# Two-layer conditioned block on one core: the opening's loads, bias rows, first normalisations and embeddings in a new arrangement

## The diff under test

The weights are laid out on the host so that a load has long rows, and the loads come in another order. The conditioning values and the first biases come in one load, issued by ScalarE, and `ada_b` for shift and scale comes as one row that a matmul with ones adds to the embedding. The first silu moves to GpSimd. Blocks 0 and 1 are centred and scaled by VectorE (`centre_scale`), then two tiles are divided and shifted by VectorE (`over_std_shift_head`), and two are divided by ScalarE (`over_std_tail`) and shifted by GpSimd (`add_shift_tail`). VectorE makes the rounded parts of the first layer's weights. The second layer's shift and scale embeddings are formed ahead of block 0's first product, whose first two parts are interleaved. The steady steps stay as they were.

```diff
+            def load_weights(w, src, h, loaded):
+                dst = weight_half(w, h)
+                sp.dma_start(dst, src[:, h * HALF:(h + 1) * HALF].rearrange("p (k n) -> p k n", n=D)
+                             ).then_inc(loaded[h], 16)
             for j in range(2):
                 half = slice(2 * j * D, (2 * j + 2) * D)
                 sp.dma_start(X[:, half], x[:, half]).then_inc(s_x0[j], 16)
-            sp.dma_start(ct[:], condT.rearrange("(k p) b -> p k b", p=P)).then_inc(s_cond, 16)
-            load_ada(0, D, 2 * D, ada_w, s_ada[0])
-            load_ada(0, 0, D, ada_w, s_ada0)
-            sp.dma_start(adab[:, 0, 0:2 * D], ada_b[:, 0:2 * D].broadcast_to([P, 2 * D])).then_inc(s_adab[0], 16)
+            load_ada(0, 1, 2, ada_w, s_ada[0])
+            load_ada(0, 0, 1, ada_w, s_ada0)
+            load_weights(w1[0], ssm_bwd_w1, 0, s_w1l[0])
             load_x(1, 1)
-            for h, w in enumerate((ssm_w1, bwd_w1)):
-                sp.dma_start(weight_half(w1[0], h), w.rearrange("(k p) n -> p k n", p=P)).then_inc(s_w1l[0][h], 16)
-            for h, w in enumerate((ssm_w2, bwd_w2)):
-                sp.dma_start(weight_half(w2[0], h), w.rearrange("(k p) n -> p k n", p=P)).then_inc(s_w2l[0][h], 16)
-            sp.dma_start(b1s[:], b1).then_inc(s_bias, 16)
+            load_ada(1, 0, 2, ffada_w, s_ada[1])
+            load_weights(w1[0], ssm_bwd_w1, 1, s_w1l[0])
+            for h in range(2):
+                load_weights(w2[0], ssm_bwd_w2, h, s_w2l[0])
+            load_ada(0, 2, 3, ada_w, s_adag[0])
+            load_ada(1, 2, 3, ffada_w, s_adag[1])
             load_x(2, 0)
-            sp.dma_start(mask8[:], mask).then_inc(s_maskl, 16)
-            load_ada(1, 0, 2 * D, ffada_w, s_ada[1])
-            load_ada(0, 2 * D, 3 * D, ada_w, s_adag[0])
-            load_ada(1, 2 * D, 3 * D, ffada_w, s_adag[1])
-            sp.dma_start(adab[:, 1, :], ffada_b.broadcast_to([P, 3 * D])).then_inc(s_adab[1], 16)
+            sp.dma_start(adab[:, 1, :], ffada_b.broadcast_to([P, 3 * D])).then_inc(s_adab, 16)
             sp.dma_start(adab[:, 0, 2 * D:], ada_b[:, 2 * D:].broadcast_to([P, D])).then_inc(s_adabg, 16)
             sp.dma_start(b2s[:], b2.broadcast_to([P, 3, D])).then_inc(s_b2, 16)
+            sp.dma_start(mask8[:], mask).then_inc(s_maskl, 16)
             sp.wait_ge(s_x[1], 16)
...
+            def add_shift_tail(b):
+                part = norm[:, HEAD * D:NT * D].rearrange("p (t d) -> p t d", d=D)
+                pool.wait_ge(s_shift, 1)
+                pool.wait_ge(s_over, b + 1)
+                nc.gpsimd.tensor_tensor(part, part, shift[0][:].unsqueeze(1).broadcast_to([P, NT - HEAD, D]),
+                                        ALU.add).then_inc(s_norm, 1)
+            pool.wait_ge(s_tanh, 1)
+            nc.gpsimd.tensor_scalar(th[:], th[:], 1.0, 0.5, ALU.add, ALU.mult).then_inc(s_th1, 1)
+            pool.wait_ge(s_th1, 1)
+            nc.gpsimd.tensor_tensor(silu[:].rearrange("p k (b r) -> p (k b) r", r=P // B),
+                                    th[:].unsqueeze(2).broadcast_to([P, KD * B, P // B]),
+                                    ct.unsqueeze(2).broadcast_to([P, KD * B, P // B]),
+                                    ALU.mult).then_inc(s_silu, 1)
             pool.wait_ge(s_const, 1)
             reciprocal_std(0, 0)
-            part = norm[:, HEAD * D:NT * D].rearrange("p (t d) -> p t d", d=D)
-            pool.wait_ge(s_scale, 1)
-            pool.wait_ge(s_xtail0, 1)
-            nc.gpsimd.tensor_tensor(part, part, scale1[0][:].unsqueeze(1).broadcast_to([P, NT - HEAD, D]),
-                                    ALU.mult).then_inc(s_scaled0[1], 1)
-            pool.wait_ge(s_shift, 1)
-            pool.wait_ge(s_scaled0[1], 1)
-            nc.gpsimd.tensor_tensor(part, part, shift[0][:].unsqueeze(1).broadcast_to([P, NT - HEAD, D]),
-                                    ALU.add).then_inc(s_norm, 1)
-            split_lo(w1_lo[0], w1[0], w1_hi[0], 0, 1)
+            add_shift_tail(0)
+            split_lo(w1_lo[0], w1[0], w1_hi[0], 0, s_whi, 1)
+            split_lo(w1_lo[0], w1[0], w1_hi[0], 1, s_whi, 2)
             reciprocal_std(1, 1)
-            split_lo(w1_lo[0], w1[0], w1_hi[0], 1, 2)
-            split_lo(w2_lo[0], w2[0], w2_hi[0], 0, 3)
-            add_shift(1, 0)
+            add_shift_tail(1)
+            split_lo(w2_lo[0], w2[0], w2_hi[0], 0, s_whi, 3)
...
+            act.dma_start(cond[:], cond_b1).then_inc(s_cond, 16)
+            act.dma_start(brow[:], ada_b[:, 0:2 * D]).then_inc(s_brow, 16)
             act.wait_ge(s_cond, 16)
-            nc.scalar.activation(th[:], ct[:], ACT.Tanh, scale=0.5).then_inc(s_tanh, 1)
+            nc.scalar.activation(th[:], ct, ACT.Tanh, scale=0.5).then_inc(s_tanh, 1)
             act.wait_ge(s_const, 1)
...
+            def over_std_tail(b):
+                act.wait_ge(s_cent, 2 * b + 1)
+                act.wait_ge(s_rstd, b + 1)
+                if b > 0:
+                    act.wait_ge(s_T, b)
+                for t in range(HEAD, NT):
+                    ins = nc.scalar.activation(norm[:, t * D:(t + 1) * D], xhat[:, t * D:(t + 1) * D], ACT.Copy,
+                                               scale=rstd[b][:, t:t + 1])
+                ins.then_inc(s_over, 1)
...
-            normalise(0, 0, 0, norm, (2, 3), s_xtail0)
-            split_hi(w1_hi[0], w1[0], s_w1l[0], 0)
-            split_hi(w1_hi[0], w1[0], s_w1l[0], 1)
+            act.wait_ge(s_emb, 2)
+            nc.scalar.activation(shift[0][:], embed_rows(0)[0], ACT.Copy).then_inc(s_shift, 1)
+            over_std_tail(0)
             n_high(0, 0)
-            split_hi(w2_hi[0], w2[0], s_w2l[0], 0)
-            normalise(1, 1, 0, xhat, (2, 3), s_xhat)
-            act.wait_ge(s_bias, 16)
             gelu(0, 0, 0, 0)
             gelu(0, 0, 0, 1)
-            split_hi(w2_hi[0], w2[0], s_w2l[0], 1)
+            over_std_tail(1)
             gelu(0, 0, 0, 2)
             gelu(0, 0, 0, 3)
             n_high(1, 1)
-            act.wait_ge(s_scaled, 1)
-            normalise(2, 0, 0, xhat, range(NT), s_xhat)
+            act.wait_ge(s_head, 2)
+            normalise(2, 0, 0)
...
+            def centre_scale(b, tiles):
+                for t in tiles:
+                    ins = nc.vector.scalar_tensor_tensor(xhat[:, t * D:(t + 1) * D],
+                                                         X[:, b * BW + t * D:b * BW + (t + 1) * D],
+                                                         mv[b][:, t, 0:1], scale1[0][:], ALU.subtract, ALU.mult)
+                ins.then_inc(s_cent, 1)
+            def over_std_shift_head(b):
+                dve.wait_ge(s_rstd, b + 1)
+                dve.wait_ge(s_shift, 1)
+                dve.wait_ge(s_cent, 2 * b + 2)
+                if b > 0:
+                    dve.wait_ge(s_T, b)
+                for t in range(HEAD):
+                    ins = nc.vector.scalar_tensor_tensor(norm[:, t * D:(t + 1) * D], xhat[:, t * D:(t + 1) * D],
+                                                         rstd[b][:, t:t + 1], shift[0][:], ALU.mult, ALU.add)
+                ins.then_inc(s_head, 1)
+            def split_hi(dst, src, loaded, h):
+                dve.wait_ge(loaded[h], 16)
+                nc.vector.tensor_copy(weight_half(dst, h), weight_half(src, h)).then_inc(s_whi, 1)
...
+            nc.vector.memset(ones[:], 1.0).then_inc(s_ones, 1)
             tile_stats(0, 0, 0, first=True)
             dve.wait_ge(s_stat, 1)
             variance(0, 0)
-            dve.wait_ge(s_tanh, 1)
-            nc.vector.tensor_scalar(th[:], th[:], 1.0, 0.5, ALU.add, ALU.mult).then_inc(s_th1, 1)
-            dve.wait_ge(s_th1, 1)
-            nc.vector.tensor_tensor(silu[:].rearrange("p k (b r) -> p (k b) r", r=P // B),
-                                    th[:].rearrange("p k b -> p (k b)").unsqueeze(2).broadcast_to([P, KD * B, P // B]),
-                                    ct[:].rearrange("p k b -> p (k b)").unsqueeze(2).broadcast_to([P, KD * B, P // B]),
-                                    ALU.mult).then_inc(s_silu, 1)
-            neg_mean_rstd(0, 0)
-            normalise_head(0, norm)
-            scale_row(0)
-            part = norm[:, 0:HEAD * D].rearrange("p (t d) -> p t d", d=D)
+            dve.wait_ge(s_emb, 1)
+            nc.vector.tensor_scalar(scale1[0][:], embed_rows(0)[1], 1.0, None, ALU.add).then_inc(s_scale, 1)
             dve.wait_ge(s_scale, 1)
-            dve.wait_ge(s_xhead, 1)
-            nc.vector.tensor_tensor(part, part, scale1[0][:].unsqueeze(1).broadcast_to([P, HEAD, D]),
-                                    ALU.mult).then_inc(s_scaled0[0], 1)
-            shift_row(0)
-            dve.wait_ge(s_shift, 1)
-            dve.wait_ge(s_scaled0[0], 1)
-            nc.vector.tensor_tensor(part, part, shift[0][:].unsqueeze(1).broadcast_to([P, HEAD, D]),
-                                    ALU.add).then_inc(s_head0, 1)
+            centre_scale(0, (2, 3))
+            centre_scale(0, (0, 1))
+            over_std_shift_head(0)
```

(176 more changed lines are left out.)

21 lines of the change are left out of this document (9 added, 12 removed).

## What the kernel has to compute

```python
emb = silu(t) @ ada_w + ada_b
shift, scale, gate_msa = split(emb, 3, axis=1)
norm = where(m, layernorm(x) * (1.0 + scale[:, None]) + shift[:, None], 0.0)
fwd = gelu(norm @ ssm_w1 + ssm_b1) @ ssm_w2 + ssm_b2
bwd = gelu(norm @ bwd_w1 + bwd_b1) @ bwd_w2 + bwd_b2     # the two flips cancel
x = x + gate_msa[:, None] * where(m, fwd + bwd, 0.0)
shift_mlp, scale_mlp, gate_mlp = split(silu(t) @ ffada_w + ffada_b, 3, axis=1)
ff_norm = layernorm(x) * (1.0 + scale_mlp[:, None]) + shift_mlp[:, None]
return x + gate_mlp[:, None] * (gelu_tanh(ff_norm @ ff_w1 + ff_b1) @ ff_w2 + ff_b2)
```

## The kernel as it stood

| what | us |
|---|---|
| median of the timed runs (lowest, highest) | 219.68 (219.6, 220.82) |
| profiled execution, span | 218.3 |
| TensorE busy, of the span | 209.3 (96%) |
| VectorE, ScalarE, GpSimd busy | 173.8, 133.6, 114.6 |
| TensorE busy in 28 to 32 us, and in 32 to 40 us | 4.00 of 4.00, 8.00 of 8.00 |
| VectorE busy in 28 to 32 us, and in 32 to 40 us | 3.93, 5.29 |
| granted TensorE clock, all of the stretches asked for | 1.00 |
| gelu, and rounding of one hidden part, mean (ScalarE) | 0.655, 0.598 |
| one half of a weight's low part (GpSimd), mean | 1.277 |

### Its profile

How to read it: one execution, slowest core, us unless ns; L and a number is a source line. 1 busy time by engine, 2 the same in 40 slices (tenths; PEclk the granted TensorE clock), 3 DMA queues, 4 the chain that set the end, 5 groups by cost and what they waited for, 6 DMA issues and landing times.

```text
span 218.3 us, 3691 instructions
## 1 busy us (share of the span) xinstructions
PE 209.3 (96%) x1325; PEld 183.9 (84%) x1325; DVE 173.8 (80%) x362; ACT 133.6 (61%) x233; POOL 114.6 (52%) x82
## 2 busy tenths in 40 slices
PE   7859999999999999999999999999999999999994
PEld 2437688799899989899989999899999999899993
DVE  3499995998979797899999798877888787554745
ACT  3357857485756749496497758494857667444600
POOL 1296663747264562947755553646474654424420
PEclk9999999999999999999999999999999999999999
DMA  5999680000000000000000000020202001020205
GB/s 178 277 374 354 196 275 22 0 3 2 0 0 3 0 2 2 0 0 0 3 0 0 0 3 0 2 101 0 96 0 96 0 17 80 0 96 0 96 3 192
DMA packets 7421, 13.48 MB, mean 62 GB/s; under 512 B 1136, under 2 KB 4592, under 8 KB 7408
## 3 DMA queue, kind: packets, MB, share of 16 engines
q1 hardware_dynamic: 7408, 13.31, 17.7%
HBM read 9.12 MB, written 4.19 MB: 61 GB/s over the span
## 4 chain that ended last, share of the span: by engine, by line
PE 83%; DVE 7%; DMA 3%; ACT 2%; POOL 2%; issue 1%; SPq 1%; DVEq 0%; POOLq 0%
PE ps_o L687 40%; PE ps_h L668 36%; PE ps_n L655 6%; DMA adab<-ada_b 3%; DVE g_lo L464 1%; DVE norm L452 1%; DVE n_lo L459 1%; ACT xhat L354 1%; POOL norm L271 1%; ACT n_hi L361 1%; DVE xhat L505 1%; POOL norm L275 1%; PE ps_n L687 1%; DVE stats L433 1%; DVE nmr L446 0%
## 5 line engine op out<-in xcount | busy, mean ns | idle before, releaser
L366 ACT ACTIVATE ps_h<-ps_h,b1s 128x512 f32<-128x512 f32 x64 | 42.0, 655 | 59.5 <-PE ps_h L668 59.3
L687 PE MATMUL ps_o<-w_hi,g_hi 128*128 128x256 f32 x252 | 72.3, 287 | 0.4 <-DVE g_lo L464 0.4
L687 PE MATMUL ps_o<-w_hi,g_lo 128*128 128x256 f32 x252 | 71.3, 283 | 0.0
L687 PE MATMUL ps_o<-w_lo,g_hi 128*128 128x256 f32 x252 | 71.3, 283 | 0.0
L250 POOL TENSOR_TENSOR gated<-gated,gateb 128x512 f32<-128x512 f32 x30 | 38.8, 1294 | 53.9 <-DVE gated L471 53.6
L464 DVE TENSOR_TENSOR g_lo<-ps_h,g_hi 128x512 fp32r<-128x512 f32 x64 | 43.8, 687 | 23.1 <-ACT g_hi L369 23.0
L668 PE MATMUL ps_h<-n_hi,w_hi 128*128 128x512 f32 x128 | 50.5, 394 | 0.6 <-ACT n_hi L361 0.6
L668 PE MATMUL ps_h<-n_hi,w_lo 128*128 128x512 f32 x128 | 50.7, 396 | 0.0
L687 PEld LDWEIGHTS ps_o<-w_hi,g_hi 128*128 128x128 f32 x252 | 48.1, 191 | 2.9 <-DVE g_lo L464 1.0
L687 PEld LDWEIGHTS ps_o<-w_lo,g_hi 128*128 128x128 f32 x252 | 48.2, 191 | 1.6
L687 PEld LDWEIGHTS ps_o<-w_hi,g_lo 128*128 128x128 f32 x252 | 48.1, 191 | 0.0
(11 more groups left out here) (57 smaller groups left out, 175.6 us busy)
## 6 DMA issues: line engine op xcount, KB each, us to landing
X<-x SPq DMA_DIRECT2D x7, 512.0 KB, 7.5
y<-X SPq DMA_DIRECT2D x7, 512.0 KB, 2.6
w<-ff_w SPq DMA_DIRECT2D x4, 256.0 KB, 6.3
adaw<-ada_w SPq DMA_DIRECT2D x3, 256.0 KB, 5.9
X<-x SPq DMA_DIRECT2D x2, 256.0 KB, 2.9
w<-ssm_w SPq DMA_DIRECT2D x2, 256.0 KB, 8.1
w<-bwd_w SPq DMA_DIRECT2D x2, 256.0 KB, 8.1
adaw<-ffada_w SPq DMA_DIRECT2D x1, 512.0 KB, 7.8
```

The source lines that it names most:

```text
L366: nc.scalar.activation(ps_h[:, c, :], ps_h[:, c, :], func, bias=b1s[:, f * HC + c:f * HC + c + 1]).then_inc(s_gelu, 1)
L687: ins = nc.tensor.matmul(dst, g[:, c, t * P:(t + 1) * P], w[:, c, :], start=(c == 0 and n == 0), stop=(c == HC - 1 and n == 2))
```

## Timing with the edit

Run time went up by 1.1%.

| what | before | after |
|---|---|---|
| median, first measurement, us | 219.68 (219.23 to 220.82) | 222.42 (222.2 to 226.15) |
| ratio, 95% interval | | 1.0109 [1.0079, 1.0139] |
| median, on another chip, us | 219.95 | 226.08 (224.53 to 226.62) |
| ratio, 95% interval | | 1.0281 [1.0246, 1.0316] |
| profiled execution, span, us | 218.3 | 224.3 |

The kernel is slower, by 1.1% on one chip and 2.8% on another. The ratios are of fast executions alone, without those over 1.5% above the fastest of the same kernel (the 226.15 us here), while the medians are of all of them. The first trace after is of the 226.15 us execution, well above that measurement's median, so a second trace (224.53 us) stands beside it. They differ in the opening alone; both are read here.

The account below looks back on a forecast made before the run. TensorE, unbroken from about 28 us, was taken to set the end, so only the start of block 0's second product counted. Of 3 us gained early, 0.5 to 1 us would reach it: 219.68 - 0.8 = 218.9 us, range 216.8 to 220.6.

Parts of the forecast that it names:

- the early gain: Opening up to block 0's second product: of 3 us gained early, about 0.5 to 1 us was to reach that product.
- that queue: VectorE's row of operations from the first g_lo to the rows releasing block 0's second product: 10.2 us, from 17.7 to 27.9.
- up to 1 us: VectorE in the opening: one operation caught behind GpSimd was to cost up to this much more, beside the 10.2 us.
- the 0.85 reckoned: Block 1's head on VectorE, one item of the 10.2 us row, was given 0.85 us.
- the front was to be 3 us earlier: Opening: scale row ready near 7.2 us instead of 9.90, block 0's last transpose near 11.7 instead of 14.7.
- The slower case of the prediction: VectorE's copies and block 1's head collide with GpSimd two or three times, 1 us each: 221.2 us; slower by over 1%, chance 0.08.

## Review

### Why the prediction was wrong

The prediction was 218.9 us (216.8 to 220.6), a small gain; measured were 222.42 us, and 226.08 us on another chip.

**The main cause.** VectorE's queue in the rebuilt opening. After the change VectorE idles 2.9 us for the first rounded hidden part (`g_hi`), and only then starts block 1's centring, the low parts of the hidden values (four `g_lo`), the weights' rounding, statistics and nmr (minus the mean times the reciprocal standard deviation, of block 2), all ahead of `n_lo`, the low part of block 1's normalised values. TensorE therefore waits 3.1 us for `n_lo` (0.55 before), block 0's second product starts at 32.24 and 30.72 us in two traces (28.30 before), and from there on TensorE has next to no slack (one wait of 0.4 us, as before). Within or just behind that wait its granted clock goes from 1.00 to 0.50, for 6.8 us, and from the second product's start to the end it takes 192.0 us or more where it took 190.0. It is shown by moving VectorE's operations alone: with block 1's centring ahead of the first `g_lo` the kernel took 222.25 against 226.08 us on the same chip, and its second product started 1.57 us earlier in the trace; moving the nmr alone behind `n_lo` cut the wait from 3.12 to 1.36 us and the start by 1.76 us. With both moves and the old number of warm-up matmuls, the rest of the change left in, the kernel took 219.62 us, level with before (219.95 us there), and the second product started at 27.26 us. The two moves were not run together without the warm-up matmuls, so the shares of the three are not split exactly.

**Right: the place where the early gain is lost.** The prediction had VectorE idle about 2.4 us before the first `g_lo` and then bound by its own queue. Measured were 2.9 us, and the second product did hang on that queue.

**Wrong: that queue was mis-sized.** It was given 10.2 us, from the first `g_lo` to the second layer's rows; it took 11.9 us in both traces. The reason was in hand, the operations caught behind GpSimd, but it was booked as "up to 1 us" beside the sum instead of in it. Block 1's head (two tiles divided and shifted) took 1.73 us for the 0.85 reckoned, with GpSimd's shift running from just before it; block 0's head, without that, took 0.88. The nmr took 1.22 us and 0.54 of waiting for the reciprocal, and where GpSimd was not in its way, 0.15 us.

**Wrong: the front was to be 3 us earlier.** The sum had block 0's last transpose at 11.7 us, the first product at 13.8 and the first hidden part rounded at 17.7. Measured: transposes done at 14.67 us (13.16 in the second trace) against 14.68 before, the first product at 16.05 and 14.53 against 15.45, and the first `g_lo` at 20.06 and 18.54. Two terms were missing. The bias matmuls were given nothing; each is a pair of instructions that takes 0.69 us at full pace and 1.22 at half. And with 8 warm-up matmuls instead of 12 ahead of them, embeddings ran at half pace, both in one trace and the second in the other, 2.08 us in place of 1.13, so that the shift row, which all normalised tiles need, was ready at 11.52 us, no earlier than before (11.49). With the four warm-up matmuls put back alone, both embeddings ran at full pace and the kernel took 224.3 against 226.08 us on the same chip. The last transpose then stood at 13.42 us, so 1.7 us of the 3 were missing at full pace too.

**Wrong: no term for the clock.** The sum had the second product's start move the end one to one. Behind a wait of some 3 us of TensorE 2.0 us more were lost: the 12 matmuls of the first tile took 2.90 us for 1.43, the rest went to those behind them. In two traces with half clock for 3.4 instead of 6.8 us (nmr moved; all three edits) 0.7 us was lost there. The slower case of the prediction, a second product near 30 us and 221.2 us, had the collisions, but left this out too. The Trainium skill, "TensorE: Matmul & The Clock Gate", section "What's actually happening", says that a clock gate sets TensorE to 1.2 or 2.4 GHz by how busy it has been recently; the traces agree, as only these two levels stand in a settled stretch (0.50 and 1.00).

**Not the main cause.** The second layer's embeddings ahead of the first product: put back behind it, the second product started 0.9 us earlier and the kernel took 224.53 us, which can't be told from the changed kernel beside it; and with them in place the kernel with the three edits was level with before.

**Left open.** Why the changed kernel took 222.4 us on one chip and 226.1 on another, while the kernel before differed by 0.3 us. The traces show an opening with slow and one with less slow embeddings, which is 1.5 us. The executions near 222.4 us have no trace; the three from 222.2 to 222.42 us show a mean clock of 0.990 to 0.991 (the one of 222.9 us 0.983), those on the other chip 0.977 to 0.985, so they ran for less time at half clock. The run with the nmr moved was on yet another chip, so its 222.36 us can't be set against either time; its trace can. Open too is what brings the clock down: it fell behind every long wait traced, but the kernel before also has executions with a mean clock of 0.984 or 0.992, and none of them was traced.

### What to carry to other kernels

When an opening is rebuilt, sum the queue of the engine that takes over, with every operation that runs beside GpSimd at its blocked length, and look for an operation placed behind a wait it doesn't need: here 2.5 us of work stood behind a 2.9 us idle. Small operations for the next block do not belong ahead of the one for which TensorE is waiting. A wait of TensorE can cost more than its length, so a change that makes an early wait longer is to be charged with the stretch at half clock that may follow, here up to 2.0 us.

### What the runs showed of the hardware

- The same four matmul instructions of an embedding took 1.10 to 1.13 us or 2.08 us, while the granted clock of the first trace reads 1.00 in those microseconds; in the second trace a stretch at 0.50 (8 to 11 us) is on record. At the very start the durations tell the pace, the recorded clock need not.
- The granted clock fell in every trace of the changed kernel and its variants. Behind waits of 2.6 to 3.1 us it was at half for 6.8 us (four traces), behind one of 2.8 us (centring moved), one of 1.36 us (nmr moved) and one of 1.05 us (three edits) for 3.4 us. Two executions with the nmr moved and two with the three edits show a mean clock of 1.00. So the fall isn't in step with the length of the wait, and a shorter wait did not rule it out.
- VectorE's nmr on 128x4 values took 0.15 us alone and 1.22 us when it began 0.06 us after a GpSimd operation of 1.26 us; it ended when that did. The Trainium skill, "SBUF — State Buffer", section "Who interferes with whom", says that a VectorE instruction with two SBUF inputs contends with a GpSimd instruction that reads SBUF, that the shared ports are an exclusive lock, and that the order of issue decides who blocks. The trace agrees, with these two numbers.
- A matmul with one row of weights (1x128, for the bias) is not small: its two instructions take 0.69 us, more than half of the 1.13 us of a whole embedding, which is two matmuls with 128 rows each.
